# Layer 2 attention: a ScalarE copy and two VectorE maxima change their place in the queue

## What was changed

Two engines get the same instructions in another order; none is added, removed or resized.

```diff
@@ att_act
-                if score:
-                    att_exp(act, u + 1, 1, 0)
                 if u + 2 < UNITS:
                     values(u + 2)
                 if score:
+                    att_exp(act, u + 1, 1, 0)
                     att_exp(act, u + 1, 3, 1)
                     att_exp(act, u + 1, 1, 1)
@@ att_dve
                 if score:
-                    for t, hd in MAX_ORDER:
+                    for t, hd in MAX_ORDER[:6]:
                         att_max(dve, u + 1, t, hd)
                 if 0 <= u < UNITS:
                     transposed(u, 1)
                 if project:
                     att_rope(dve, u + 3, 0)
                 if score:
+                    for t, hd in MAX_ORDER[6:]:
+                        att_max(dve, u + 1, t, hd)
                     inverse(u + 1, 0)
```

## What the kernel has to compute

```python
q = split_heads(x @ Wq)
k = split_heads(x @ Wk)
v = split_heads(x @ Wv)
q = apply_rope(q)
k = apply_rope(k)
sim = jnp.einsum('bid,bjd->bij', q, k) * scale
causal = jnp.tril(jnp.ones((t, t), dtype=bool))
sim = jnp.where(causal[None], sim, -jnp.inf)
attn = jax.nn.softmax(sim, axis=-1)
out = jnp.einsum('bij,bjd->bid', attn, v)
out = out.reshape(b, h, t, d).transpose(0, 2, 1, 3).reshape(b, t, h * d)
return out @ Wo + bo
```

## Where the time went without the edit

| | before |
|---|---|
| median of 3 runs | 1410.15 us (1403.95 to 1413.9) |
| profiled execution, time | 1407.76 us |
| profiled execution, span | 1405.9 us |
| PE busy | 1180.9 us, 84% of the span |
| DVE busy | 948.7 us, 67% |
| ACT busy | 908.7 us, 65% |
| POOL busy | 674.0 us, 48% |
| chain that ended last, by engine | PE 68%, DVE 14%, issue 7%, ACT 6%, POOL 2% |
| attention of layer 2 | scores from 326 us, last unit's products until 708 us |
| mean granted TensorE clock | 0.938 of full speed |

### Its profile

How to read it: one execution, slowest core, us unless ns; L and a number is a source line. 1 busy time by engine, 2 the same in 40 slices (tenths; PEclk the granted TensorE clock), 3 DMA queues, 4 the chain that set the end, 5 groups by cost and what they waited for, 6 DMA issues and landing times.

```text
span 1405.9 us, 28323 instructions
## 1 busy us (share of the span) xinstructions
PE 1180.9 (84%) x10612; PEld 703.3 (50%) x10612; DVE 948.7 (67%) x2292; ACT 908.7 (65%) x2160; POOL 674.0 (48%) x682
## 2 busy tenths in 40 slices
PE   7787048757999999999879899997898879898878
PEld 5333048734555555555424466563555543555543
DVE  3454842246777777777463899996788864788864
ACT  3664001125777777777658788885888862788862
POOL 1022035527766666667330222223778740778740
PEclk8997559879999999999999999999999999999999
DMA  9002105530000000000020000000000000000000
GB/s 331 1 0 60 57 15 184 164 110 25 1 1 1 1 2 1 1 1 1 1 105 0 2 2 2 2 2 32 2 2 2 2 2 0 2 2 2 2 2 30
DMA packets 20678, 40.70 MB, mean 29 GB/s; under 512 B 3859, under 2 KB 13595, under 8 KB 19902
## 3 DMA queue, kind: packets, MB, share of 16 engines
q1 hardware_dynamic: 18494, 37.14, 7.7%
q0 software_dynamic: 2048, 1.74, 0.5%
HBM read 33.17 MB, written 6.55 MB: 28 GB/s over the span
## 4 chain that ended last, share of the span: by engine, by line
PE 68%; DVE 14%; issue 7%; ACT 6%; POOL 2%; DMA 1%; another core or an unknown queue 1%; SPq 0%; DVEq 0%; POOLq 0%; ACTq 0%
PE bank L1141 5%; PE bank L1559 5%; PE pair L1087 4%; PE bank L1547 4%; PE bank L1537 4%; PE bank L1128 4%; PE bank L1565 4%; PE bank L2316 3%; DVE bank L1290 3%; PE pair L1796 2%; PE bank L1148 2%; PE bank L2031 2%; PE pair L1098 2%; PE pair L2051 2%; PE pair L2028 2%
## 5 line engine op out<-in xcount | busy, mean ns | idle before, releaser
L1368 POOL TENSOR_TENSOR rope_part<-rope_part,rope_tab 128x512 f32<-128x512 f32 x64 | 82.4, 1287 | 96.5 <-DVE rope_part L1284 96.5
L1612 POOL TENSOR_TENSOR win_soft_alibi<-win_soft_alibi,win_inv_alibi 128x384 f32<-128x384 f32 x64 | 51.7, 828 | 147.8 <-DVE win_inv_alibi L1596 147.7
L2254 POOL TENSOR_TENSOR win_part<-win_part,scaled_tab 128x512 f32<-128x512 f32 x64 | 81.8, 1278 | 77.0 <-DVE win_part L2190 76.6
L1210 ACT ACTIVATE soft<-bank,neg_max 128x256 f32<-128x256 f32 (+3 forms) x224 | 111.7, 511 | 3.5 <-DVE neg_max L1290 0.6
L1128 PE MATMUL bank<-ident,soft 128*128 128x128 f32 x640 | 104.4, 286 | 9.5 <-ACT softT L1226 3.6
L1128 PEld LDWEIGHTS bank<-ident,soft 128*128 128x128 f32 x640 | 68.1, 141 | 86.8 <-ACT softT L1226 44.1
L1380 POOL TENSOR_SCALAR soft<-soft,exp_inv 128x128 f32<-128x128 f32 (+1 forms) x128 | 95.6, 763 | 13.0 <-DVE exp_inv L1314 13.0
L1290 DVE CUSTOM_DVE_ANT_0 bank<-bank,att_mask 128x128 f32<-128x128 f32 (+3 forms) x224 | 96.8, 505 | 0.0
L1226 ACT ACTIVATE softT<-bank 128x512 f32<-128x512 f32 x128 | 77.6, 606 | 27.3 <-PE bank L1128 27.3
L279 POOL TENSOR_SCALAR h<-ln_norm,mod 128x512 f32<-128x512 f32 x28 | 24.3, 870 | 147.8 <-DVE ln_norm L263 147.8
L1572 ACT ACTIVATE win_soft_local<-bank,win_neg_max_local,rq 128x128 f32<-128x128 f32 x256 | 92.8, 476 | 0.0
(11 more groups left out here) (407 smaller groups left out, 3365.1 us busy)
## 6 DMA issues: line engine op xcount, KB each, us to landing
moe_w<-in_moe_w SPq DMA_DIRECT2D x8, 960.0 KB
y_tok<-in_moe_w SPq DMA_DIRECT2D x8, 960.0 KB
y_dram<-zeros SPq DMA_DIRECT2D x8, 256.0 KB
htok_dram<-htok SPq DMA_DIRECT2D x2, 1024.0 KB
y_tok<-y_dram SPq DMA_DIRECT2D x8, 256.0 KB, 4.7
att_w<-in_att_w SPq DMA_DIRECT2D x1, 1536.0 KB, 7.8
att_w<-in_local_w SPq DMA_DIRECT2D x1, 1536.0 KB, 9.6
wmod<-in_wmod SPq DMA_DIRECT2D x1, 1152.0 KB, 7.5
```

Source lines behind the costliest of these rows:

```text
L1210: nc.scalar.activation(soft[par][:, hd, TILE_AT[t]:TILE_AT[t] + keys(t)], score_at(t, hd), ACT.Exp, scale=-1.0, bias=neg_max[:, par, n:n + ...
L1368: nc.gpsimd.tensor_tensor(rope_part[2 * piece + 1][:, :], rope_part[2 * piece + 1][:, :], rope_tab[:, 2 * piece + 1, :], ALU.mult).then_in ...
L1612: nc.gpsimd.tensor_tensor(a["soft"][u % 2][:, js, :], a["soft"][u % 2][:, js, :], a["inv"][:, u % 2, js].unsqueeze(2).to_broadcast([128, 4 ...
L2254: nc.gpsimd.tensor_tensor(swapped, swapped, scaled_tab[:, 2 * j + 1, :], ALU.mult) \
```

## On the chip

The kernel now needs 0.58% less time.

| | before | after |
|---|---|---|
| median | 1409.04 us (20 runs, 1402.83 to 1415.47) | 1401.53 us (20 runs, 1390.88 to 1408.97) |
| ratio to before, 95% interval | | 0.9942 (0.9918 to 0.9965) |
| profiled execution, span | 1405.9 us | 1390.8 us |
| PE / DVE / ACT / POOL busy | 84 / 67 / 65 / 48% | 85 / 68 / 65 / 48% |
| chain by engine | PE 68%, DVE 14%, ACT 6% | PE 72%, DVE 11%, ACT 6% |

The change makes the kernel 0.6% faster, 8.2 us (4.9 to 11.6) of 1409. The two profiled executions differ by 15.1 us, more than the medians do: the one of after is among the faster of its 20 runs, the one of before is near its median. So the difference of the two spans isn't the gain, and I read the stage itself.

A forecast was written before the change was run, and what follows sets the result against it. TensorE was taken to set the pace except for one hole before the query projection. 9.0 - 1.1 + 0.8 + 1.2 = 9.9 us, with the clock 12.6 us less, took 1408.95 to 1396.4 us; range 1389 to 1404 us.

The forecast's parts named there:

- rival A: End of the attention stage: the clock falls all the same, only 9.9 us gained, 1399.1 us; chance 0.28.
- 28 units: Units with idle time before the query projection: the projection starts 0.32 us earlier in each, 9.0 us less.
- four bias additions: In one unit in eight, the values' products wait 0.28 us for the delayed residual add, four times: 1.1 us more.
- start of the stage: The first query projection follows the copy of the values sooner, 0.7 us, plus 0.1 us of hole: 0.8 us less.
- two waits at fill 2: Last units without a next projection: two 1.4 us waits for VectorE's copy shrink to about 0.78 us, 1.2 us less.
- sum without the clock: Units, bias adds, start and end of the attention stage together: 9.9 us less.
- clock at the end of the stage: Between 689 and 697 us: less idle time keeps TensorE's clock up, saving an estimated 2.7 us.
- The mechanism: Attention units: the V projection alone releases the values' copy; fill 2 finds its copy ready; unit 11.54 to 11.22 us.
- The hole: TensorE's idle time before the query projection, waiting for ScalarE's copy of the values: from 0.42 to about 0.1 us.
- B: Before the query projection: TensorE waits for nothing, 12.2 instead of 9.0 us, 15.8 us less, 1393.1 us; chance 0.10.
- C: TensorE stalls at fill 2 or 3 as long as before the projection; 1404 to 1407 us; chance 0.11.
- D: VectorE late at the residual add in every unit; at 1 us delay it costs 13 us, 1422 us; chance 0.06.

The follow-up runs named there:

- the ScalarE half alone: On the kernel before: only ScalarE's copy of the values put ahead of the second exponential, VectorE unchanged; 0.9992 of before, unit 11.54 us.
- the VectorE half: On the kernel before: only VectorE's copy of fill 1 and query rotation put ahead of the last two maxima, ScalarE unchanged; 1.0012 of before, unit 11.46 us.
- the kernel with the copy alone ahead: On the changed kernel: query rotation put back behind the last two maxima, so only VectorE's copy of fill 1 precedes them; 0.9911 of before, unit 11.14 us.

## Review

### Why the prediction held

The measured median is 1401.53 us, inside the range and 5 us above the forecast, and the ratio lies within 1% of no change, as expected. By the total alone, 8.2 us less, rival A (9.9 us) came nearer than the forecast (12.6 us). Term by term:

| term | predicted us | measured us |
|---|---|---|
| 28 units | -9.0 (0.32 each) | -10.9 (0.39 each) |
| four bias additions | +1.1 | +3.3 |
| start of the stage | -0.8 | -0.7 |
| two waits at fill 2 | -1.2 | -1.2 |
| sum without the clock | -9.9 | -9.5 |
| clock at the end of the stage | -2.7 | none to -2.9, by trace |

- **The mechanism** was right: the copy of the values is released by the V projection, fill 2 by a copy that no longer waits for maxima, and the gain needs both, as the two halves showed: the ScalarE half alone left the unit at 11.54 us, the VectorE half at 11.46 us. The hole itself shrank from 0.42 to 0.11 us, as worked out. The unit gained 0.08 us more than I gave it, the hold of fill 2 that no row listed as idle time of PE.
- **The bias addition** is the term that I got wrong most. I moved it by its listed 0.46 us. In its new place it runs into GpSimd's rotation and takes 0.92 us. I had even asked whether VectorE's work beside GpSimd gets slower, and asked it only of the two maxima: the addition reads and writes SBUF alone, the maxima have an input in PSUM. The Trainium skill (Advanced Engine Details and Errata, GPSIMD Details) names VectorE instructions in a two-port mode among the conflicts, and the runs agree in so far as the maxima kept their time and the addition did not; that the addition runs in such a mode no row says. A term of 1.1 us measured 3.3 us. That the sum still came out is luck: this error and the one on the unit cancel.
- **The start** came as worked out: the query projection follows 0.69 us after the V projection instead of 1.39 us, and fill 0 comes 10.14 instead of 10.85 us after the start of that V projection (327.56 to 337.70 us, against 328.50 to 339.35 us). TensorE's timeline of the changed kernel there:

```profile
327.56 1.16 PE L1090 MATMUL pair<-att_w,h 128*128 128x128 f32 x8
329.41 1.12 PE L1087 MATMUL pair<-h,att_w 128*128 128x512 f32 x2 [0.69 <-ACT v_tok L1233]
...
337.70 0.66 PE L1128 MATMUL bank<-ident,soft 128*128 128x128 f32 x4 [1.38 <-POOL soft L1381]
```

- **The clock** I took as part of the forecast, and rival A as the other case. The traces say: in between. The fall came in two of six traces with the short waits, in three of three with the long ones, and cost 1.5 to 2.9 us of the end where it came. Counted as a mean of the ends (22.1 us with long waits, 19.6 us with short) the change gains 2.5 us there, of which 0.6 us are the wait itself, so about 1.9 us from the clock, if the difference is not chance. The rule of the Trainium skill (TensorE: Matmul & The Clock Gate, What's actually happening), that recent activity releases the half-rate clock, agrees with the direction; that it settles a given run is more than the traces bear out.
- **The totals and the clock.** The runs also have their span and mean granted clock on record. Over the 18 runs of before that the experiments were compared with the clock is 0.9374 on average, over the 20 runs of the change 0.9372, and the mean spans are 1407.5 and 1398.6 us. An estimate of the time at the 1.2 GHz level from these, 2 x (1 - clock) x span, is 176 us for both; the 95% interval of the difference is some 6 us to either side. So the totals show no gain from the clock, and no sign, within these 6 us, that the change makes falls outside the stage more frequent. The 8.9 us between the mean spans are near the 9.5 us of the sum without the clock.
- **What stays open.** With 1.9 us of the clock the change should gain 9.5 + 1.9 = 11.4 us; two series measured 8.2 us (4.9 to 11.6) and 6.9 us (2.8 to 10.8, 0.9951 of 1408.67 us). The 9.5 us lie in both intervals, the 11.4 us at the upper end of the first and above the second. A gain of 1.9 us from the clock is too small to be told from none in these totals.

Of the rivals, B (the hole closes whole) and C (the next wait takes over) did not come; C is what the ScalarE half does alone. D, VectorE late at the residual addition, came in the four units with the bias, for a reason that D did not name.

### What to carry to other kernels

A hole on the engine that sets the pace can have a second wait a few hundredths of a microsecond behind it: look at what the next instruction waits for, and move both; here the first alone gained nothing. When an instruction is moved in time, its duration may not move with it: look at what the other engines do at the new place, above all GpSimd beside VectorE instructions that work from SBUF to SBUF. And read a gain of half a per cent from a stretch of the stage in which the clock stands still, not from the difference of two spans.

### What the runs showed of the hardware

- Of VectorE's addition (128x512, SBUF to SBUF, one input) and GpSimd's rotation, the one that started first kept its time: VectorE first by 0.11 us, 0.46 and 1.49 us; GpSimd first by 0.64 us, 0.92 and 1.27 us. All four instances of a kernel behaved alike, in before as in the kernel with the copy alone ahead.
- A hold that the PE row does not list as idle cost 0.08 us in each unit, as a late weight load (0.03 us) and slower transposes (0.05 us).
- TensorE's granted clock fell to 1.2 GHz at the end of the stage behind waits of 0.84 and 1.41 us in three traces of three, and behind waits of 0.84 and 0.8 us in two of six; in the other four it stayed at 2.4 GHz.
